# Completing a layer's transposed input in open PSUM banks behind a scan, and the order of two batches behind it

**Profile.** The page is one execution under the profiler, slowest core; times in us unless marked ns, Lnnn a source line. Parts: engine busy times, 40 slices in busy tenths (PEclk is TensorE's granted clock), DMA queues, the critical chain, the costliest instruction groups (busy, mean ns, idle before and its releaser), DMA issues.

```text
span 625.2 us, 10254 instructions
## 1 busy us (share of the span) xinstructions
PE 531.3 (85%) x3840; PEld 278.2 (44%) x3856; DVE 307.8 (49%) x810; ACT 266.2 (43%) x578; POOL 123.9 (20%) x123
## 2 busy tenths in 40 slices
PE   4899888999898777999999999759878899499884
PEld 3565543346355333555555556425424334144332
DVE  4746489966376522000000001736567894587772
ACT  1246546564634362333333331335605557046553
POOL 9314501011110108800000000125721001010000
PEclk9999999999968798999999997769969999679997
DMA  5711310000220200000000000320141010200000
GB/s 139 305 49 41 80 53 25 2 3 2 77 51 8 69 2 1 1 1 0 1 2 0 1 1 3 95 59 3 18 84 21 17 19 2 42 2 22 6 10 10
DMA packets 41482, 20.77 MB, mean 33 GB/s; under 512 B 19464, under 2 KB 40521, under 8 KB 41290
## 3 DMA queue, kind: packets, MB, share of 16 engines
q1 hardware_dynamic: 38560, 15.43, 10.2%
q10 hardware_dynamic: 2872, 4.68, 2.1%
HBM read 6.54 MB, written 0.79 MB: 12 GB/s over the span
## 4 chain that ended last, share of the span: by engine, by line
PE 53%; DVE 22%; issue 7%; DMA 7%; ACT 5%; SPq 4%; POOL 1%; DVEq 0%; ACTq 0%; POOLq 0%
PE st_ps L917 13%; DVE rowmax L1259 13%; PE st_ps L929 9%; PE st_ps L872 7%; PE ring L836 5%; PE o_ps L909 5%; SPq L732 3%; DMA q_pack<-qp 2%; PE ring L813 2%; ACT probs_e L1092 2%; PE ring L988 2%; DMA q_pack<-shift_t 2%; PE ring L999 1%; PE ring L819 1%; DMA z_scratch<-attn 1%
## 5 line engine op out<-in xcount | busy, mean ns | idle before, releaser
L1259 DVE TENSOR_REDUCE rowmax<-ring 128x1 f32<-128x512 f32 (+1 forms) x288 | 183.5, 684 | 39.5 <-PE ring L836 29.6
L1092 ACT ACTIVATE probs_e<-st_ps 128x1024 f32<-128x1024 f32 x144 | 144.8, 1024 | 96.2 <-PE st_ps L872 80.2
L917 PE MATMUL st_ps<-dist_sb,idb_sb 128*128 128x512 bf16 x252 | 97.7, 394 | 0.1
L836 PE MATMUL ring<-k_odd,q_pack 96*128 96x256 bf16 (+1 forms) x224 | 67.2, 360 | 23.4 <-DMA q_pack<-qp 6.5
L1205 ACT ACTIVATE w_sb<-st_ps 64x2 f32<-64x2 f32 x255 | 42.2, 165 | 92.1 <-PE st_ps L929 92.1
L929 PEld LDWEIGHTS st_ps<-w_sb 64*64 64x64 f32 x508 | 47.7, 131 | 59.2 <-ACT w_sb L1205 59.2
L929 PE MATMUL st_ps<-w_sb 64*64 64x2 f32 x508 | 69.4, 204 | 4.2 <-ACT w_sb L1205 4.2
L1439 DVE TENSOR_TENSOR w_sb<-w_sb 64x512 f32<-64x512 f32 x1 | 0.7, 684 | 135.4 <-ACT w_sb L1205 135.4
L1478 POOL TENSOR_TENSOR rs<-ve,half 128x2 f32<-128x2 f32 x20 | 14.1, 706 | 261.8 <-DVE ve L1330 196.9
L872 PE MATMUL st_ps<-q_pack,k_odd 128*128 128x256 bf16 x320 | 56.9, 294 | 7.7 <-DMA q_pack<-shift_t 5.4
L836 PE MATMUL ring<-k_even,q_pack 96*128 96x512 bf16 x128 | 48.3, 407 | 6.8 <-DMA q_pack<-qp 3.7
(11 more groups left out here) (186 smaller groups left out, 636.1 us busy)
## 6 DMA issues: line engine op xcount, KB each, us to landing
q_pack<-qp SPq DMA_DIRECT2D x72, 64.0 KB, 2.0
k_even<-kp SPq DMA_DIRECT2D x24, 128.0 KB
k_odd<-kp SPq DMA_DIRECT2D x24, 128.0 KB, 2.4
w_sb<-in_w ACTq DMA_DIRECT2D x1, 2048.0 KB
k_odd<-kp SPq DMA_DIRECT2D x18, 64.0 KB
tok_sb<-in_toks ACTq DMA_DIRECT2D x1, 832.0 KB, 7.7
q_pack<-shift_t SPq DMA_DIRECT2D x36, 4.0 KB
ctxT_sb<-in_ctx_t SPq DMA_DIRECT2D x1, 512.0 KB, 5.8
```

The lines of the kernel that those rows point to most:

```text
L836: last = nc.tensor.matmul(to, q_rows(u, 0, rows_n)[:, h * T + qt * 128:h * T + (qt + 1) * 128], k_rows(u, 0, rows_n)[:, h * n_keys:(h + 1) ...
L917: nc.tensor.matmul(st_ps[1][:, 0:512], idb_sb[:, :], dist_sb[:, :, :].rearrange("p t k -> p (t k)"), start=True, stop=True)
L1092: nc.scalar.activation(probs_e[n % 3][:, :], st_ps[n % 2][:, :], ACT.Exp, scale=exp_scale(STEPS[n][0])).then_inc(exp_done, 1)
L1259: nc.vector.tensor_reduce(rowmax[gi % 2][:, qt, j0:j0 + n], src[:, :].rearrange("p (h k) -> p h k", h=n), AX_X, ALU.max)\
```

**Timings so far.**

- runs: 631.65 us median of three (629.17 to 707.47)
- the profiled execution's own time: 627.04 us
- its span in the profile: 625.2 us
- TensorE products / weight loads busy: 531.3 us (85%) / 278.2 us (44%)
- VectorE busy: 307.8 us (49%)
- ScalarE busy: 266.2 us (43%)
- GpSimd busy: 123.9 us (20%)
- the scan: 244.3 to 379.8 us
- granted TensorE clock, 380.0 to 398.9 us: 0.73 of full speed
- granted TensorE clock, 405.5 to 422.0 us: 0.65 of full speed

**Task.**

```python
def step(s, u_t):
    s = jax.nn.silu(s @ A.T) + u_t
    return (s, s)
_, states = jax.lax.scan(step, zeros((batch, 64)), U.transpose(1, 0, 2))   # 256 steps
x = residual + jnp.einsum('tbs,sh->bth', states, Cmat)
x = x + mod[:, None, :]
...
# the layer behind it: q, k and v are all projections of x
a = softmax(q @ k.T / sqrt(256)); a = a * triu(ones); x = layernorm(x + a @ v)
```

**Patch.** The layer's transposed input is no longer made from X behind the scan. Two new items, `preT`, run before it, one for each batch: each opens a ring bank and adds the row vector, the transposed X and, for batch 0, Cmat times the scan's inputs UT. Behind the scan `xT` adds Cmat times G and a copy goes to XT: on VectorE for batch 0, on ScalarE for batch 1. G is no longer added to UT in a pass of its own; `ssm`, which brings X itself up to date, now multiplies both and stands behind the first steps of the next layer. Keys of units 6 and 7 get buffers of their own, their first part is written by ScalarE, and the load of unit 6's keys is issued from ScalarE's queue. The second batch's loads are placed behind the first batch's second and third shift, the values of both batches behind the second `xT`, and the last layer's key loads behind the z loads. ScalarE runs a one-column SiLU before the scan and a one-column exponential behind it, so that their tables are loaded there. One dummy product fewer stands before the scan, and five more stand behind its first product.

```diff
-WARM_UP = (8, 3, 2, 1)
+WARM_UP = (8, 3, 1, 1)
+FIRST_BURST = 5
...
-    line([("kload", 11)], ("maskprep",), last_values(7))
+    line([("kload", 11)], ("maskprep",), last_values(7), ("zload", 7))
...
+    underway = ("step", STEP_AT[(GROUP_AT[(6, 0)], 1)])
+    line([("win", 5), ("preT", 0), ("uproj", 5), ("preT", 1), ("scan",)], ("uproj", 4), ("mod2",))
+    line([("xT", 0), ("kproj", 6)], ("scan",))
+    line([("xT", 0), ("qproj", 6), ("xT", 1)])
+    line([("xT", 1)], ("kproj", 6))
+    line([("scores", GROUP_AT[(6, 0)], 0)], ("xT", 1))
+    line([("vproj", 6)], ("xT", 1))
+    line([("vproj", 7)], underway)
+    line([("qload", 7)], ("shift", GROUP_AT[(6, 1)]))
+    line([("kload", 7)], ("shift", GROUP_AT[(6, 2)]))
+    line([("kload", 10)], ("zload", 6))
+    line([("cnorm", 10)], underway)
     for b in range(B):
-        line([("ssm", b), ("xT", b), ("qproj", 2 * SA2 + b), ("qsplit", 2 * SA2 + b), ("qload", 2 * SA2 + b)], ("scan",))
-    line([("cnorm", 10)], ("scan",))
+        line([("xT", b), ("qproj", 2 * SA2 + b), ("qsplit", 2 * SA2 + b), ("qload", 2 * SA2 + b)])
+        line([("ssm", b)], underway)
+        line([("zadd", 2 * SA2 + b)], ("ssm", b))
...
+        kp_self = [w_sb[:, at:at + PARTS * T // 2].bitcast(BF16).rearrange("p (n t) -> p n t", n=PARTS) for at in (W_COLS["q1"][0], W_COLS["w3"][0])]
...
 # TensorE
                 nc.tensor.matmul(scan_ps, W("at", S_STATE), UT[:, :, :].rearrange("p t b -> p (t b)"),
                                  start=True, stop=False, skip_group_check=True).then_inc(scan_pre, 1)
+                keep_clock(FIRST_BURST)
...
                 elif kind == "xT":
-                    taken(pe, ("ssm", item[1]))
-                    turn(item, X[item[1]])
+                    b = item[1]
+                    if b == 0:
+                        pe.wait_ge(first_state, 1)
+                        pe.wait_ge(scan_g, T - 1)
+                    dst = ring[BANK[("preT", b)][0]]
+                    if b == 1:
+                        nc.tensor.matmul(dst[:, 0:T], W("cmat", S_STATE), UT[:, :, b], start=False, stop=False, skip_group_check=True)
+                    nc.tensor.matmul(dst[:, 0:T], W("cmat", S_STATE), G[:, :, b], start=False, stop=True, skip_group_check=True).then_inc(full(("preT", b)), 1)
...
+                elif kind == "preT":
+                    b = item[1]
+                    taken(pe, ("mod2",))
+                    taken(pe, ("oproj", 2 * CA1 + b))
+                    dst = claim(pe, item)
+                    for qt in range(QT):
+                        nc.tensor.matmul(dst[:, qt * 128:(qt + 1) * 128], modrow[:, b, :], ones_row[:, :], start=(qt == 0), stop=False, skip_group_check=True)
+                    for qt in range(QT):
+                        nc.tensor.matmul(dst[:, qt * 128:(qt + 1) * 128], X[b][:, qt, :], id_sb[:, :], start=False, stop=False, skip_group_check=True)
+                    if b == 0:
+                        taken(pe, ("uproj", 2 * CA1))
+                        nc.tensor.matmul(dst[:, 0:T], W("cmat", S_STATE), UT[:, :, b], start=False, stop=False, skip_group_check=True)
...
                 elif kind == "ssm":
                     b = item[1]
-                    pe.wait_ge(states_done, 1)
                     dst = claim(pe, item)
                     for qt in range(QT):
                         to = dst[:, qt * 128:(qt + 1) * 128]
-                        nc.tensor.matmul(to, ones_row[:, :], modrow[:, b, :], start=True, stop=False)
-                        last = nc.tensor.matmul(to, G[:, qt * 128:(qt + 1) * 128, b], W("cmat", S_STATE), start=False, stop=True)
+                        nc.tensor.matmul(to, ones_row[:, :], modrow[:, b, :], start=(qt == 0), stop=False, skip_group_check=True)
+                        nc.tensor.matmul(to, UT[:, qt * 128:(qt + 1) * 128, b], W("cmat", S_STATE), start=False, stop=False, skip_group_check=True)
+                        last = nc.tensor.matmul(to, G[:, qt * 128:(qt + 1) * 128, b], W("cmat", S_STATE), start=False, stop=True, skip_group_check=True)
...
 # ScalarE
-                    if layer == SA0:
-                        nc.scalar.activation(kp[i % 2][:, 0, 0:n], src[:, 0:n], ACT.Identity, bias=C("bk0")).then_inc(k_parts[UNITS[u][1]], 1)
+                    if layer in (SA0, SA2):
+                        nc.scalar.activation(key_parts(u)[:, 0, 0:n], src[:, 0:n], ACT.Identity, bias=C(f"bk{layer}")).then_inc(k_parts[UNITS[u][1]], 1)
...
+                elif item == ("kload", 6):
+                    act.wait_ge(late_cleared, 2)
+                    for part in range(PARTS):
+                        if part < 2:
+                            act.wait_ge(k_parts[0], 2 + part + 1)
+                        else:
+                            act.wait_ge(keys_split, KSPLITS.index(6) + 1)
+                        for n in range(TERMS):
+                            if K_TERM[n] == part:
+                                act.dma_start(k_term(6, n).rearrange("p (h t) -> p h t", t=T), key_parts(6)[:, part, :]).then_inc(k_landed[6], 16)
...
+                elif item == ("xT", 1):
+                    src = filled(act, ("preT", 1))
+                    nc.scalar.activation(XT[1][:, :], src[:, 0:T], ACT.Copy).then_inc(free(("preT", 1)), 1)
+                elif item == ("warm", 0):
+                    nc.scalar.activation(spare[:, :], col_sb[:, 0:1], ACT.Silu)
...
                         nc.scalar.activation(G[:, t, :], scan_ps[:, (t - 1) * B:t * B], ACT.Silu).then_inc(scan_g, 1)
+                    nc.scalar.activation(spare[:, :], col_sb[:, 0:1], ACT.Exp)
...
 # VectorE
+                elif item == ("xT", 0):
+                    src = filled(dve, ("preT", 0))
+                    nc.vector.tensor_copy(XT[0][:, :], src[:, 0:T]).then_inc(free(("preT", 0)), 1)
...
-                    own(nc.vector.memset(G[:, 0, :], 0.0))
-                    after_own()
-                    dve.wait_ge(scan_g, T - 1)
-                    nc.vector.tensor_tensor(G[:, :, :], G[:, :, :], UT[:, :, :], ALU.add).then_inc(states_done, 1)
+                    nc.vector.memset(G[:, 0, :], 0.0).then_inc(first_state, 1)
```

More of the change, by code:

```diff
@@ L201, in parts @@
         "kproj": [("PE", 0.5 * wide), ("ACT", 0.4 * wide if wide == 1 else 1.2)], "ksplit": [("DVE", 1.5) if kind == "ksplit" and layer_of(item) in (SA0, SA2) else ("POOL", 1.3)], "krest": [("POOL", 1.3), ("ACT", 0.7)],
-        "kload": [("ACT" if item == ("kload", 0) else "SP", 3.9), ("DMA", 2.2)],
+        "kload": [("ACT" if item in (("kload", 0), ("kload", 6)) else "SP", 3.9), ("DMA", 2.2)],
         "vproj": [("PE", 0.6 * wide), ("ACT", 0.4 * wide)],
@@ L205, in parts @@
         "relu": [("PE", 0.5), ("ACT", 0.5)], "win": [("PE", 0.5), ("ACT", 0.5)], "uproj": [("PE", 0.5), ("ACT", 0.5)],
-        "ssm": [("PE", 0.7), ("DVE", 0.5)], "xT": [("PE", 0.3), ("ACT", 0.5)],
+        "ssm": [("PE", 0.7), ("DVE", 0.5)], "xT": [("PE", 0.5), ("ACT" if item == ("xT", 1) else "DVE", 0.5)], "preT": [("PE", 0.8)],
         "ctxstats": [("DVE", 2.8), ("POOL", 3.5)], "cnorm": [("POOL", 4.0)], "cT": [("PE", 0.5), ("ACT", 0.7)],
@@ L329 @@
 IN_RING = {"scores", "shift", "finish", "attnT", "oproj", "nT", "qproj", "kproj", "vproj", "glu", "ffout", "relu",
-           "win", "uproj", "ssm", "xT", "cT", "mod1", "mod2", "flag"}
+           "win", "uproj", "ssm", "preT", "cT", "mod1", "mod2", "flag"}
 FIRST = {"inputs": 3.0, "step": 0.03, "values": -0.6, "shift": 1.24, "finish": 0.5, "drain": 0.5, "triangle": -0.6, "scores": 0.0}
@@ L537, in build_program @@
         G = w_sb[0:S_STATE, 1536:1536 + T * B].rearrange("p (t b) -> p t b", b=B)
+        kp_self = [w_sb[:, at:at + PARTS * T // 2].bitcast(BF16).rearrange("p (n t) -> p n t", n=PARTS) for at in (W_COLS["q1"][0], W_COLS["w3"][0])]
+        spare = sb("spare", [128, 1])
         ring = [stack.enter_context(nc.psum_tensor(f"ring{k}", [128, 512], F32)) for k in range(RING)]
@@ L591, in build_program @@
         scan_g = sem("scan_g")
-        states_done = sem("states_done")
+        first_state = sem("first_state")
         out_landed = sem("out_landed")
@@ L655, in free, with key_parts @@
             return bank_free[BANK[key][0]]
+        def key_parts(u):
+            return kp_self[UNITS[u][1]] if UNITS[u][0] == SA2 else kp[KSPLITS.index(u) % 2]
         def landings(u):
@@ L661, in keys_free @@
         def keys_free(e, i):
-            if i >= 2:
+            if i >= 2 and UNITS[KSPLITS[i]][0] != SA2:
                 e.wait_ge(k_landed[KSPLITS[i - 2]], landings(KSPLITS[i - 2]))
@@ L683, in source_ready @@
             elif layer == SA2:
-                taken(e, ("xT", b))
+                taken(e, ("preT", b))
             else:
@@ L736, in _ @@
                         sp.dma_start(q_rows(u, MASK_ROW, MASK_ROW + 1), ones[0:1, 0:16 * T]).then_inc(q_landed[u], 16)
+                elif item == ("kload", 7):
+                    sp.wait_ge(late_cleared, 2)
+                    for part in range(PARTS):
+                        if part < 2:
```

(33 more changed lines are left out.)

**Effect.** New time over old: 1.010, so slower.

The changed kernel takes 636.26 us (median), the kernel before 630.45 us. The ratio is 1.010, with a 95% interval of 1.0069 to 1.0132: the change makes the kernel about 1% slower. The change was timed again beside the last experiments and came out at 1.0123 (1.0041 to 1.0204). Ratios are taken from undisturbed runs alone, so a ratio need not be the quotient of the two medians beside it.

A forecast was written before the change was run, and what follows sets the result against it. Behind the scan one chain of dependent steps sets the pace, no engine full. -9.6 - 4.7 - 0.7 + 1 + 3 = -11 us, a further 1 us from the last layer's keys: 618.5 us, 610 to 627 holding it 8 times in 10.

The forecast's parts named there:

- 4.7 us gained at the second group's step: Last layer's twelve key loads moved out of the queue: step some 2.5 us after its shift's copy instead of 7.2 us.
- 3 us for the moved work: Attention behind the scan: second batch's values and both state products, formerly hidden in the gap, cost an estimated 3 us.
- late loads: Second batch's loads leave later and may hold its scores; no size of their own in the sum.
- the strongest way to the slower side: Second batch's keys and queries, queued behind shifts, miss their groups; low clock follows: 637 us; over 2% slower 0.04.
- The first scores: Behind the scan: a shorter chain brings first scores about 9.4 us after it, near 389.3, 9.6 us earlier.
- the row of ones: Row completing the first batch's queries, before the first scores: 0.6 us estimated for its issue.
- the landing: Transfer landing before the first scores: 1.83 us within the 9.4 us after the scan.
- The start of the scan: Before the scan: the opened banks and the burst cost about 1 us.
- The table load: Before the first exponential: the table load goes, gaining an estimated 0.7 us.
- The last layer's keys: Last layer's keys no longer precede the second output's store: a further 1 us gained.
- The clock: Behind the scan: low clock after in-order engines pass the wait on, only as part of the 637 us case.

**Why the prediction was wrong.**

It forecast 618.5 us, about 12 us faster; the kernel became 5.8 us slower by the medians, 1.0% by the ratio. The direction was wrong, and most of the error lies behind the first scores. In the profiled pair, 8.7 us apart, the scan ends 3.6 us later, the way from there to the first scores is 7.3 us shorter, 3.3 us are lost from there to the second group's step, 7.4 us to the second batch's first exponential, and 1.7 us behind it.

**The main cause.** The changed order delays the middle of the attention layer. Two things do it. The second batch's query and key loads wait for the first batch's second and third shift; with those two conditions taken out the kernel took 632.31 us instead of 636.26. The 95% intervals of the two overlap, but without the five dummy products behind the scan's first product (the burst) the same edit took the kernel from 634.35 to 630.69 us, with intervals that do not overlap and the clock alike. And two state products and the second batch's values stand between the first and the second group's step; put back ahead of the first scores, they let the kernel take 1.0035 times the time of the kernel before instead of 1.0100, again with intervals that do not overlap. With both undone it took 628.14 us, a ratio of 0.9977: the slowdown is gone. With the products put back the full clock also came back sooner, so how much of this second gain is the order alone and how much the clock is not shown.

**The step that failed first: 4.7 us gained at the second group's step, and 3 us for the moved work.** The prediction counted a free queue and a shift landing early, so a step starting 2.5 us after its shift was copied instead of 7.2 us, and charged the moved work separately, as 3 us spread over a busy stage. In the trace after, the step starts 10.5 us after the copy (404.88 to 415.37 us). The moved products and scores run from 404.93 to 414.5 us, mostly at half clock, right in front of this step, and TensorE takes its work in a fixed order. A net gain of 1.7 us was forecast for these two terms, and at this step a loss of 3.3 us came. With the products put back ahead of the first scores the step starts 2.3 us after the copy: the 2.5 us were right, but not with this work in front of the step.

**The second: the second batch.** The prediction named its late loads and put them at nothing in the sum; they stood only in the strongest way to the slower side, at 637 us, with 4 chances in 100 for over 2%. It is what happened, beside the moved products. From the second group's first exponential to the second batch's first it was 15.0 us before the change and 22.4 us after it. With the loads released it was 18.3 us, 4.1 of the 7.4 us less. A further term was missed: the last layer's context transpose and its key and value products, which ran ahead of the first scores before, from 393.6 to 397.0 us, now stand in this stretch, with 3.2 us of TensorE; no run moved them by themselves.

**The first scores: right mechanism, smaller size.** 9.4 us from the scan's end were forecast and 11.9 us came; the gain is 7.3 us instead of 9.6. Copy, products and issues came near what the sum took for them (the row of ones, 0.6 us in the sum without a row of its own, took 0.65 us to issue). The term that was too small is the landing. The prediction took 1.83 us from a lone small transfer; in the chain of waits after, the last of six key loads takes 4.54 us, with six query loads issued beside it from the other queue. The Trainium skill says (DMA: Bandwidth & Descriptors, Issuing engines are not separate DMA queues) that transfers started by different engines run on the same DMA engines and interleave, and that a second issuing engine saves only issue time. The longer landing fits that; no run here put the keys back on one queue.

**The start of the scan: 1 us was forecast, 3.4 us came.** From the transposes of the normed input to the scan's second step it was 6.47 us before and 9.88 us after. The burst is 0.85 us of it (9.03 us without it), and most of the rest is the row vector and X, put into the opened banks of both batches: with these and the burst left out it was 6.79 us. The prediction gave no working for its 1 us. In the pair of traces that shows it, all of it reaches the end: with the order behind the scan undone in both, the span was 621.0 us without this work and 624.8 us with it.

**The table load: 0.7 us was forecast, nothing came.** The load of 1.28 us left the place before the first exponential (404.90 us before) for the scan's end (383.40 us after), but the first exponential still follows its step by 1.1 us in both traces. The load had been hidden behind the step's products.

**The last layer's keys: a further 1 us was forecast, nothing came.** From the next layer's first scores to the end of the span it was 163.9 us before and 164.6 us after.

**The clock.** In the prediction it stood only in the way to slower. The granted clock fell to the lower level, 1.2 GHz, behind the scan in every trace, also while TensorE was busy (12.63 of 13.80 us at a mean of 0.62 in the trace after). Dummy products in the wait before the first scores left the time where it was (635.73 us). Traces of kernels with the loads held and the later order that got the full clock back earlier spent up to 4.4 us less on the layer, but two of them, the same kernel with the clock back at the same time, are 2.1 us apart; whether the clock is the cause is open.

**What to carry to other kernels.**

A shorter path to the first result is worth only what reaches the next thing that waits. Here the first scores came 7.3 us sooner after the scan and the second group's step only 4.0 us, while a version with the first scores 5.4 us later was faster. Before moving work out of a wait, look where it lands in the fixed order of the engine. Here it stood in front of a step that others wait for, and that step started 10.5 us after its shift was copied instead of 7.2; put back into the wait it pushed the first scores back, and the end still came sooner. And where two batches share a pipeline, the second batch's loads belong in the queue as soon as the queue is empty; here it had been idle from 391.6 to 404.9 us.

**What the hardware showed that was not expected.**

ScalarE did nothing else while it issued transfers. Six key loads on ScalarE's queue took 4.20 us, and the copy of the first batch's values, whose product had ended by 388.9 us, started at 391.43 us behind them (3.98 us idle, put down to issue). In the kernel with both orders undone the next product needed that ring bank, and the wait went into the chain.

The table load took 1.28 us, and the next activation started 0.01 us behind it (383.40, then 384.69 us). The Trainium skill (ScalarE: Activation LUTs, What ACT_TABLE_LOAD costs) gives 1283 ns for the load, as here, and about 1380 ns more for a drain; no such drain shows in this trace.
